# A fused attention and expert kernel: another order of the steps in the attention slot

## The chip, the cores and the metric

One core of a Trainium2 chip. Five engines work side by side, each through its own instructions in order: TensorE (PE, matrix products into the PSUM banks), VectorE (DVE), ScalarE (ACT), GpSimd (POOL) and SyncE (SP, which here issues DMA transfers). They meet through semaphores. The metric is device time of one execution in microseconds (us), lower is better.

## The reference

64 images of 25 patches are projected to 256 columns and set ahead of 77 text rows, so N = 102 tokens an image. Then, all in float32:

```
h  = concat(patches @ W, txt)                       # 64 x 102 x 256
xn = layernorm(layernorm(h)) * ln_w + ln_b          # q, k from xn, v from layernorm(h)
q, k = l2norm per head (16 heads of 16)
res  = sigmoid((q k^T - 0.29514) * 15) * (q.gq) * (k.gk)
h  = h + (res @ v) @ Wo + bo
x2 = layernorm(h)
h  = h + top2_of_8_experts(x2)   # softmax gates, capacity by rank in the list of tokens
```

Each expert is 256 -> 1024 -> 256 with a gelu. A token's place in its expert is its rank among the tokens that chose it.

## The kernel before

Three stages stand one after another: `prepare_and_tokenise` (to about 43 us), `fusion_attention` (to about 715) and `expert_tiles` (to the end). The change lies in the second.

**Slots.** The attention stage takes images in pairs, 32 of them, in a pipeline of 42 slots written out one after the other. In slot s it normalises the rows of pair s, projects pair s - 2 (p), scores and sums pair s - 3 (a), applies the output product to pair s - 4 (o) and the router to pair s - 5 (r). Every fourth slot (`CHOOSE_AT`) chooses experts for the last four pairs; the one after it (`PLACE_AT`) turns ranks into places, and GpSimd then scatters them with 16 indirect DMAs. Each engine runs its own function `slot(s, k, ok)`, and the order inside it is the order of the lines.

**TensorE in a slot.** `turn(0)` transposes q and k of image 0 (L617); `project_qk(0)` (L661, L583); `scores(a, 0, 0)` (L631); the output product (L685, L589); `scores(a, 0, 1)`; `project_qk(1)`; `turn(1)`; `collapse(a, 0)`, which turns the gates (L643) and sums the context (L651); `scores(a, 1, 0)`; the transposes of x2 (L577); `project_v(0)`; `scores(a, 1, 1)`; the router; `project_v(1)`; `collapse(a, 1)`; the transposes of the normalised rows x1 (L577); in a choosing slot the ranks (L596). A context lies in one bank, so `collapse(a, 1)` waits until VectorE has multiplied context 0 into `cT` (L955, semaphore c_ready).

**VectorE in a slot.** Norm sums and variances, then one inverse square root for all of the slot (`inverse_sqrt`, a guess at L129 and three Newton rounds of three steps, L131 to L133, each waiting for the one ahead), interleaved step by step with the chain that chooses (`route`) or places (`place`) by `in_turn`. After it: logits, the shift of x2, norm of q and k of image 0 (L940), `cT` of image 0, norm of image 1, and x1 (L1060).

**ScalarE in a slot.** Copies and squares out of PSUM, four sigmoids (`resonance`, L760), then at the end the cast of a chunk of expert weights (L816), x2 (L784), the gates of context 1 (L769) and the high part of the turned x1 (L826).

**SyncE in a slot.** Weight chunk into the single buffer `w_stage` (L554), rows out (L557), h a second time (L542), h for two slots on (L542, L543, after x1), x2 rows (L565).

## Time and profile before

| what | value |
|---|---|
| median of 3 runs | 1399.67 us (1395.63 to 1401.66) |
| the profiled execution | 1407.9 us, span 1406.1 us |
| mean granted TensorE clock | 0.899 |
| busy in the span: PE, DVE, ACT, POOL | 89%, 61%, 42%, 31% |
| attention slots with pairs 1 to 30 in `turn(0)` | 92.75 to 669.91 us |

A share of busy time is a mean over stages, so the stage of the change is read by itself. A matmul that runs at half clock counts as busy for twice as long: busy and granted clock have to be read together. In a timeline row, the bracket at the end is how long the engine stood before the instruction, and who released it.

### The profile page before, as it was taken

To read this page: it belongs to the slowest core of one execution; us is meant where nothing else is said; L and a number is where in the kernel's file an instruction comes from. 1 tells how busy PE (TensorE), PEld (TensorE's weight loads), DVE (VectorE), ACT (ScalarE), POOL (GpSimd) and SP (SyncE) were. 2 spreads that over 40 slices of the span, in tenths; PEclk is the share of its full clock that TensorE was granted. 3 is DMA by queue.
4 is the path that set the end of the run, shared out by engine and by line. 5 is a ranking of instruction groups with operands and counts; after the bars stand their busy time and mean duration, and the time that the engine had idled before them with its cause. 6 is when DMAs were issued, how large, how long until landed. Compare 5 with 4: busy or idle time off the path is not lost. (4 is left out here: it accounts for less than half of the span.)

```text
span 1406.1 us, 37628 instructions
## 1 busy us (share of the span) xinstructions
PE 1251.8 (89%) x12445; PEld 1033.5 (74%) x12446; DVE 860.1 (61%) x2777; ACT 584.7 (42%) x1185; POOL 438.7 (31%) x357
## 2 busy tenths in 40 slices
PE   7389999999899999999705999999999999999986
PEld 5267777777677777777604888888888888888865
DVE  6767767867666677776462555555555555555553
ACT  4246555555454555555202333333333333333332
POOL 0000005040220505040352444444544444444432
PEclk9789889989888898899556999999999999999998
DMA  8212222233232423221101223322232222232222
GB/s 266 88 61 79 79 67 63 81 67 80 55 77 67 74 74 62 80 62 40 23 7 24 47 45 46 47 45 45 45 49 49 47 46 45 45 49 45 42 38 27
DMA packets 78749, 83.63 MB, mean 59 GB/s; under 512 B 26067, under 2 KB 69011, under 8 KB 78646
## 3 DMA queue, kind: packets, MB, share of 16 engines
q1 hardware_dynamic: 51718, 51.80, 14.0%
q0 software_dynamic: 25120, 28.80, 13.2%
q8 instruction: 67, 1.10, 0.3%
q10 hardware_dynamic: 1808, 1.64, 0.3%
q14 instruction: 36, 0.29, 0.1%
HBM read 51.74 MB, written 30.38 MB: 58 GB/s over the span
## 5 line engine op out<-in xcount | busy, mean ns | idle before, releaser
L1238 ACT ACTIVATE act_f<-bH,b 128x256 f32<-128x256 f32 (+1 forms) x472 | 190.1, 454 | 392.7 <-PE bH L1215 384.6
L847 POOL DMA_INDIRECT table_rows<-entry,slot_i x128 | 143.5, 1121 | 552.0 <-DVE entry L929 321.2
L1215 PE MATMUL bH<-xT,w_ffn_hi 128*128 128x256 bf16 (+1 forms) x1888 | 297.4, 266 | 1.7 <-DVE xT L1274 1.7
L1155 POOL DMA_INDIRECT out_rows<-y,to_id x109 | 180.1, 1652 | 308.1 <-DVE y L1291 155.0
L1280 DVE CAST act_hi<-act_f 128x512 bf16<-128x512 f32 (+1 forms) x236 | 96.6, 409 | 264.1 <-ACT act_f L1238 263.8
L1215 PE MATMUL bH<-xT,w_ffn_lo 128*128 128x256 bf16 (+1 forms) x944 | 247.2, 266 | 0.0
L1202 PE MATMUL bY<-w_ffn_hi,act_hi 128*128 x872 | 238.6, 274 | 0.4
L1202 PE MATMUL bY<-w_ffn_hi,act_lo 128*128 x872 | 238.3, 273 | 0.0
L1202 PE MATMUL bY<-w_ffn_lo,act_hi 128*128 x872 | 238.2, 273 | 0.0
L1215 PEld LDWEIGHTS bH<-xT,w_ffn_hi 128*128 x1888 | 176.9, 98 | 25.0 <-issue 2.3
L760 ACT ACTIVATE sig<-bS,sig_bias 102x816 f32<-102x816 f32 x128 | 120.4, 940 | 126.2 <-PE bS L631 126.1
L1281 DVE TENSOR_TENSOR act_lo<-act_f,act_hi 128x512 bf16<-128x512 f32 (+1 forms) x236 | 153.8, 652 | 8.1
L1164 POOL DMA_INDIRECT x<-xln_rows,from_id x109 | 110.0, 1009 | 56.0 <-issue 38.0
L631 PE MATMUL bS<-qkT 16*102 16x102 f32 x1024 | 103.6, 278 | 4.4 <-ACT sig L760 3.5
L631 PEld LDWEIGHTS bS<-qkT 16*102 16x102 f32 x1024 | 71.5, 171 | 41.7 <-issue 32.3
L1215 PEld LDWEIGHTS bH<-xT,w_ffn_lo 128*128 x944 | 92.6, 98 | 9.7
L1202 PEld LDWEIGHTS bY<-w_ffn_hi,act_hi 128*128 128x128 bf16 x872 | 85.4, 98 | 16.8 <-issue 5.7
L583 PE MATMUL bQK<-w_hi,x1T 128*102 128x512 bf16 x256 | 94.1, 456 | 0.0
L631 PE MATMUL bS<-odd_qT,qkT 32*102 32x102 f32 x1024 | 93.3, 256 | 0.0
L1202 PEld LDWEIGHTS bY<-w_ffn_lo,act_hi 128*128 128x128 bf16 x872 | 85.6, 98 | 10.1
L1202 PEld LDWEIGHTS bY<-w_ffn_hi,act_lo 128*128 128x128 bf16 x872 | 85.6, 98 | 9.6
L1187 PE MATMUL bX<-consts,x 128*128 128x128 f32 x218 | 35.1, 281 | 55.7 <-DMA x<-xln_rows,from_id 47.6
(207 smaller groups left out, 2127.3 us busy)
## 6 DMA issues: line engine op xcount, KB each, us to landing
w_stage<-in_w_ffn SPq DMA_DIRECT2D x32, 512.0 KB
out_rows<-h SPq DMA_DIRECT2D x32, 204.0 KB
xln_rows<-x SPq DMA_DIRECT2D x32, 204.0 KB
h<-in_txt SPq DMA_DIRECT2D x32, 154.0 KB
h_again<-in_txt SPq DMA_DIRECT2D x32, 154.0 KB
pat<-in_patches SPq DMA_DIRECT2D x12, 384.0 KB, 5.3
table_rows<-entry,slot_i POOLq DMA_INDIRECT x128
x<-xln_rows,from_id POOLq DMA_INDIRECT x109, 2.8
```

The source lines that it names most:

```text
L583: mm = nc.tensor.matmul(out, x1T[:, at, b, x, kc, :], w[:, kc, cols], start=first and i == 0, stop=i == len(parts) - 1, skip_group_check=n ...
L631: mm = nc.tensor.matmul(bS[0:N, u, (2 * c + odd) * N:(2 * c + odd + 1) * N], qkT[rows, b, KC + c, :], (odd_qT if odd else qkT)[rows, b, c, ...
L760: nc.scalar.activation(sig[0:N, b, half].rearrange("n u j t -> n u (j t)"), bS[0:N, :, 0:4 * N], ACT.Sigmoid, bias=sig_bias[0:N, :], scale ...
L847: nc.gpsimd.indirect_dma_start(dram["table"], bass.IndirectOffsetOnAxis(ap=slot_i[0:N, PAIR * first + b, i:i + 1], axis=0), entry[0:N, PAI ...
L1155: nc.gpsimd.indirect_dma_start(dram["out"], bass.IndirectOffsetOnAxis(ap=to_id[:, k % 2, h:h + 1], axis=0), y[:, k % 2, h], None, compute_ ...
L1164: nc.gpsimd.indirect_dma_start(x[:, k % 2, h], None, dram["xln"], bass.IndirectOffsetOnAxis(ap=from_id[:, k % 2, h:h + 1], axis=0)).then_i ...
L1187: mm = nc.tensor.transpose(x_ps[:, c, h * P:(h + 1) * P], x[:, (k - UP) % 2, h, c * P:(c + 1) * P], m.ident_f)
L1202: mm = nc.tensor.matmul(out, a[:, at, f, rows], rhs, start=False, stop=f == FC - 1 and w is m.w_ffn_lo)
L1215: mm = nc.tensor.matmul(bH[b][:, f * TILE:f * TILE + P * row_parts(u)], lhs, xT[:, at, p, kc, 0:P * row_parts(u)], start=i == 0, stop=i == ...
L1238: ins = nc.scalar.activation(act_f[:, 2 * b + f, cols], bH[b][:, f * TILE:f * TILE + P * row_parts(u)], ACT.Gelu, bias=m.b1[:, bass.ds(e * ...
L1280: st.do(v.tensor_copy(act_hi[:, at, part, cols], act_f[:, part, cols]))
L1281: v.tensor_tensor(act_lo[:, at, part, cols], act_f[:, part, cols], act_hi[:, at, part, cols], ALU.subtract).then_inc(q["act_ready"], 1)
```

## The change

Seven moves, all in the attention stage:

1. VectorE makes `cT` of image 0 as a third chain among the Newton rounds (`first_context`, five empty turns first), not after the norm of q and k. The chains in `in_turn` each wait for their own last step, no longer for all steps of a round.
2. The transposes of x1 run in the next slot behind `project_qk(0)`; ScalarE's high part and VectorE's low part move with them.
3. The ranks go to the next slot behind `scores(a, 0, 0)` and write the bank of the second projection, bQK1, in place of bKT. Their reading moves with them, and `project_qk(1)` waits for it.
4. x2 and the weight cast move between ScalarE's first two sigmoids; x2 is made a slot later. The gates of context 1 move to the start of ScalarE's next slot.
5. `w_stage` gets two buffers, `h_again` goes from two to one and is loaded one pair later.
6. On VectorE the logits copy stands behind the norm of image 0, and x1 ahead of the norm of image 1.
7. The bf16 copy of the identity, which nothing reads, is gone.

```diff
-    left = list(chains)
+    left = [(chain, 0) for chain in chains]
     while left:
-        left = [chain for chain in left if next(chain, None) is not None]
-        steps.settle()
+        going = []
+        for chain, last in left:
+            if last:
+                steps.eng.wait_ge(steps.sem, steps.base + last)
+            if next(chain, None) is not None:
+                going.append((chain, steps.n))
+        left = going
...
-                    if late(s, 1):
-                        sp.wait_ge(q["w_hi_ready"], s)
-                        sp.wait_ge(q["w_lo_ready"], s)
-                    sp.dma_start(w_stage[:], dram["w_ffn"][bass.ds(s, 1)].rearrange("o p c -> p (o c)")).then_inc(q["w_loaded"], 16)
+                    if late(s, 2):
+                        sp.wait_ge(q["w_hi_ready"], s - 1)
+                        sp.wait_ge(q["w_lo_ready"], s - 1)
+                    sp.dma_start(w_stage[:, s % 2], dram["w_ffn"][bass.ds(s, 1)].rearrange("o p c -> p (o c)")).then_inc(w_loaded[s % 2], 16)
                 if ok(OUT, SLOTS):
                     sp.wait_ge(q["h2_ready"], o + 1)
                     sp.dma_start(rows_of(dram["out"], o), h2[0:N, o % 2]).then_inc(out_stored[o % 2], 16)
-                if ok(OUT - 2, SLOTS):
-                    load(h_again, o + 2, h_again_loaded)
+                if ok(OUT - 1, SLOTS):
+                    load(h_again, o + 1, q["h_again_loaded"])
+                if ok(OUT + 1, SLOTS):
+                    sp.wait_ge(q["x2_ready"], o)
+                    sp.dma_start(rows_of(dram["xln"], o - 1), x2[0:N]).then_inc(q["xln_stored"], 16)
                 if ok(-2, SLOTS):
                     sp.wait_ge(q["x1_ready"], s + 1)
-                    load(h, s + 2, h_loaded)
-                if ok(OUT, SLOTS):
-                    sp.wait_ge(q["x2_ready"], o + 1)
-                    sp.dma_start(rows_of(dram["xln"], o), x2[0:N]).then_inc(q["xln_stored"], 16)
+                    load(h[:, s % 2], s + 2, h_loaded[s % 2])
...
+                    if b == 1 and k == PLACE_AT and ok(PLACE, SLOTS):
+                        pe.wait_ge(q["pos_read"], s - 1 - ROUTE)
...
+                if ok(1, SLOTS):
+                    pe.wait_ge(q["x1_ready"], s)
+                    if ok(ROUTE + 1, SLOTS):
+                        pe.wait_ge(q["lg_read"], r)
+                    transposes(x1, q["x1T_done"])
                 if has_a:
                     scores(a, 0, 0)
+                if k == PLACE_AT and ok(PLACE, SLOTS):
+                    pe.wait_ge(q["masks_ready"], s - 1 - ROUTE)
+                    pe.wait_ge(q["qn_ready"], 2 * min(p, SLOTS))
+                    ranks()
...
-                if ok(0, SLOTS):
-                    pe.wait_ge(q["x1_ready"], s + 1)
-                    if has_r:
-                        pe.wait_ge(q["lg_read"], r + 1)
-                    elif late(s, 1):
-                        pe.wait_ge(q["x1T_lo"], s)
-                    transposes(x1, q["x1T_done"])
-                if k == CHOOSE_AT and ok(PLACE - 1, SLOTS):
-                    pe.wait_ge(q["masks_ready"], s - ROUTE)
-                    pe.wait_ge(q["qkT_ready"], 2 * a + 2 if has_a else 2 * SLOTS)
-                    ranks()
...
+                if has_o:
+                    keep_gates(o, 1)
                 if has_a:
                     keep_turned(0)
                 if has_p:
                     squares_of(0)
+                if ok(1, SLOTS):
+                    act.wait_ge(q["x1T_done"], s)
+                    if late(s, 3):
+                        act.wait_ge(q["v_done"], 2 * (s - 1) - 2)
+                    nc.scalar.copy(x1T[:, (s - 1) % 2, :, 0], xT_ps).then_inc(q["x1T_hi"], 1)
                 if has_a:
                     resonance(a, 0, 0)
+                if ok(OUT + 1, SLOTS):
+                    keep_x2(0)
+                    keep_x2(1)
+                if ok(0, SLOTS):
+                    act.wait_ge(w_loaded[s % 2], 16 * (s // 2 + 1))
+                    nc.scalar.copy(m.w_ffn_hi[:, bass.ds(s, 1)].rearrange("p o c -> p (o c)"), w_stage[:, s % 2]).then_inc(q["w_hi_ready"], 1)
+                if has_a:
                     resonance(a, 0, 1)
                 if has_p:
                     squares_of(1)
...
                     resonance(a, 1, 1)
                 if has_p:
                     keep_v(1)
-                if ok(0, SLOTS):
-                    act.wait_ge(q["w_loaded"], 16 * (s + 1))
-                    nc.scalar.copy(m.w_ffn_hi[:, bass.ds(s, 1)].rearrange("p o c -> p (o c)"), w_stage[:]).then_inc(q["w_hi_ready"], 1)
-                if has_o:
-                    keep_x2(0)
-                    keep_x2(1)
-                if has_a:
-                    keep_gates(a, 1)
-                if ok(0, SLOTS):
-                    act.wait_ge(q["x1T_done"], s + 1)
-                    if late(s, 2):
-                        act.wait_ge(q["v_done"], 2 * s - 2)
-                    nc.scalar.copy(x1T[:, s % 2, :, 0], xT_ps).then_inc(q["x1T_hi"], 1)
...
+                def first_context():
+
+                    for _ in range(5):
+                        yield True
+                    gate_collapse(a, 0)
...
+                if k == PLACE_AT and ok(PLACE, SLOTS):
+                    read_ranks(s - 1 - ROUTE)
+                if ok(1, SLOTS):
+                    dve.wait_ge(q["x1T_hi"], s)
+                    v.tensor_tensor(x1T[:, (s - 1) % 2, :, 1], xT_ps, x1T[:, (s - 1) % 2, :, 0], ALU.subtract).then_inc(q["x1T_lo"], 1)
...
+                if has_a:
+                    chains.append(first_context())
                 st.settle()
                 in_turn(st, *chains)
-                if has_r:
-                    if k == CHOOSE_AT and ok(PLACE - 1, SLOTS):
-                        dve.wait_ge(q["ex_ready"], s - ROUTE)
-                    dve.wait_ge(q["lg_done"], r + 1)
-                    at = slice(PAIR * ((k - ROUTE) % RING), PAIR * ((k - ROUTE) % RING + 1))
-                    v.tensor_copy(logits[0:N, at], lg_ps[0:N, :].rearrange("n (b e) -> n b e", e=E)).then_inc(q["lg_read"], 1)
                 if ok(0, SLOTS) or has_p or has_o:
                     dve.wait_ge(q["inv_ready"], s + 1)
                 if has_o:
...
                     st.mark(v.tensor_tensor(ln_scale[0:N], now[:, NV1:NR2], now[:, NR2:NCOLS], ALU.mult))
                 if has_p:
                     normalise(0)
-                if has_a:
-                    gate_collapse(a, 0)
-                if has_p:
-                    normalise(1)
+                if has_r:
+                    if k == CHOOSE_AT and ok(PLACE - 1, SLOTS):
+                        dve.wait_ge(q["ex_ready"], s - ROUTE)
+                    dve.wait_ge(q["lg_done"], r + 1)
+                    at = slice(PAIR * ((k - ROUTE) % RING), PAIR * ((k - ROUTE) % RING + 1))
+                    v.tensor_copy(logits[0:N, at], lg_ps[0:N, :].rearrange("n (b e) -> n b e", e=E)).then_inc(q["lg_read"], 1)
                 if ok(0, SLOTS):
                     st.settle()
                     if late(s, 1):
...
                     for b in range(PAIR):
                         ins = v.tensor_scalar(x1[0:N, b], h[0:N, s % 2, b], mv[0:N, 0, b, 0:1], ln_scale[0:N, b:b + 1], ALU.subtract, ALU.mult)
                     ins.then_inc(q["x1_ready"], 1)
-                if k == CHOOSE_AT and ok(PLACE - 1, SLOTS):
-                    read_ranks(s - ROUTE)
+                if has_p:
+                    normalise(1)
```

(x2 in `keep_x2` is now that of pair o - 1, with the inverse roots of the slot before.)

**ScalarE, from the last sigmoid of a plain slot into the next slot.** Names: `sig` a sigmoid, `vg` values and gates, `w_ffn_hi` the weight cast, `x<-h` x2, `cg` gates of a context, `x1T` turned norm rows, `qkT` turned q and k, `qk_sq` squares. Before:

```order
L760 ACTIVATE sig<-bS,sig_bias 102x816
L752 COPY vg<-bV 102x288
L816 CAST w_ffn_hi<-w_stage 128x1024
L784 ACTIVATE x<-h,x_shift,inv 102x256 x2
L769 COPY cg<-bC 128x204
L826 CAST x1T<-bT 128x2x204
L744 COPY qkT<-bKT 128x408
L745 ACTIVATE odd_qT<-bKT,consts 128x204
L776 ACTIVATE qk_sq<-bQK 102x512
L760 ACTIVATE sig<-bS,sig_bias 102x816 x2
L776 ACTIVATE qk_sq<-bQK 102x512
L744 COPY qkT<-bKT 128x408
```

Now:

```order
L761 ACTIVATE sig<-bS,sig_bias 102x816
L753 COPY vg<-bV 102x288
L770 COPY cg<-bC 128x204
L745 COPY qkT<-bKT 128x408
L746 ACTIVATE odd_qT<-bKT,consts 128x204
L777 ACTIVATE qk_sq<-bQK 102x512
L801 CAST x1T<-bT 128x2x204
L761 ACTIVATE sig<-bS,sig_bias 102x816
L786 ACTIVATE x<-h,x_shift,inv 102x256 x2
L809 CAST w_ffn_hi<-w_stage 128x1024
L761 ACTIVATE sig<-bS,sig_bias 102x816
```

The weight cast and both x2 have left the slot's end and stand between the first and the second sigmoid; the cast of the norm rows stands ahead of the first.

**VectorE, the end of the inverse root of a plain slot.** Names: `inv`, `inv_t` the Newton steps, `cT` context 0 times its gates, `qn` normalised q and k, `x_shift` for x2, `x<-h` the norm rows x1. Before:

```order
L132 SCALAR_TENSOR_TENSOR inv_t<-inv_t,squares 102x70
L133 SCALAR_TENSOR_TENSOR inv<-inv_t,inv 102x70
L1038 COPY logits<-bT 102x16
L1044 SCALAR_TENSOR_TENSOR x_shift<-mv,inv 102x2
L1047 TENSOR_TENSOR ln_undo<-inv,squares 102x2
L1048 TENSOR_TENSOR ln_scale<-inv 102x2
L940 TENSOR_TENSOR qn<-bQK,inv 102x512
L955 TENSOR_TENSOR cT<-bC,cg 128x204
L940 TENSOR_TENSOR qn<-bQK,inv 102x512
L1060 TENSOR_SCALAR x<-h,mv,ln_scale 102x256 x2
```

Now:

```order
L137 SCALAR_TENSOR_TENSOR inv_t<-inv_t,squares 102x70
L958 TENSOR_TENSOR cT<-bC,cg 128x204
L138 SCALAR_TENSOR_TENSOR inv<-inv_t,inv 102x70
L136 TENSOR_TENSOR inv_t<-inv 102x70
L137 SCALAR_TENSOR_TENSOR inv_t<-inv_t,squares 102x70
L138 SCALAR_TENSOR_TENSOR inv<-inv_t,inv 102x70
L1051 SCALAR_TENSOR_TENSOR x_shift<-mv,inv 102x2
L1054 TENSOR_TENSOR ln_undo<-inv,squares 102x2
L1055 TENSOR_TENSOR ln_scale<-inv 102x2
L943 TENSOR_TENSOR qn<-bQK,inv 102x512
L1063 COPY logits<-bT 102x16
L1069 TENSOR_SCALAR x<-h,mv,ln_scale 102x256 x2
```

`cT` has moved from behind the first norm to behind the sixth of ten steps; the logits copy, which waits for the router's product, from ahead of the first norm to behind it.

**SyncE's queue, from the rows out of one slot to the weight chunk of the next**, with the semaphores waited for. Before:

```order
L557 DMA out_rows<-h 102x2x256 [waits h2_ready]
L542 DMA h_again<-tok_rows 25x2x256
L543 DMA h_again<-in_txt 77x2x256
L542 DMA h<-tok_rows 25x2x256 [waits x1_ready]
L543 DMA h<-in_txt 77x2x256
L565 DMA xln_rows<-x 102x2x256 [waits x2_ready]
L554 DMA w_stage<-in_w_ffn 128x1024 [waits w_lo_ready,w_hi_ready]
```

Now:

```order
L561 DMA out_rows<-h 102x2x256 [waits h2_ready]
L546 DMA h_again<-tok_rows 25x2x256
L547 DMA h_again<-in_txt 77x2x256
L566 DMA xln_rows<-x 102x2x256 [waits x2_ready]
L546 DMA h<-tok_rows 25x2x256 [waits x1_ready]
L547 DMA h<-in_txt 77x2x256
L558 DMA w_stage<-in_w_ffn 128x1024 [waits w_lo_ready,w_hi_ready]
```

The chunk's load stood behind the store of x2 and the reading of the one buffer (in the middle of the slot); it now stands right behind the loads of h, which wait for x1, and the x2 store stands ahead of them.

## Rows read from the trace of the kernel before

**Rows 1.** The page, TensorE's granted clock in 40 equal slices, tenths of full speed
```profile
PEclk9789889989888898899556999999999999999998
```

**Rows 2.** Windows: us; busy us of PE, PEld, DVE, ACT, POOL; clock, DMA share, GB/s
```profile
92.75:669.91 577.16, 540.10 (x6004) 418.76 (x6003) 410.82 (x1520) 318.40 (x581) 108.92 (x96) 0.87 0.28 70
...
242.50:258.90 16.40, 15.71 (x200) 12.38 (x198) 12.82 (x44) 10.50 (x20) 1.07 (x1) 1.00 0.30 85
...
397.33:416.01 18.68, 17.99 (x200) 14.19 (x198) 12.81 (x44) 10.69 (x19) 0.00 (x0) 0.87 0.36 84
...
374.00:397.00 23.00, 21.27 (x236) 16.46 (x237) 15.49 (x51) 12.65 (x23) 17.71 (x16) 0.82 0.38 62
```

**Rows 3.** The waits of 92.75 to 669.91: us in total, times, longest us
```profile
PE bC L643 <- DVE cT L955: 33.1, 29, 2.0
```

**Rows 4.** Timeline of PE, a full-speed slot: start us, us, engine, instruction [idle before <-releaser]
```profile
257.03 0.69 PE L643 MATMUL bC<-consts,gate_q 102*128 102x102 f32 x4 [0.69 <-DVE cT L955]
...
258.49 0.57 PE L577 MATMUL bT<-consts,x 102*128 102x102 f32 x4
...
258.90 0.51 PE L617 MATMUL bKT<-consts,qn 102*128 102x102 f32 x4
```

**Rows 5.** Timeline of VectorE, TensorE and SyncE's queue, end of a plain slot
```profile
407.34 0.20 DVE L129 TENSOR_SCALAR inv<-squares 102x70 int32<-102x70 int32 x1
...
411.30 0.17 DVE L1038 COPY logits<-bT 102x16 f32<-102x16 f32 x1 [1.36 <-PE bT L589]
...
411.62 0.69 DVE L940 TENSOR_TENSOR qn<-bQK,inv 102x512 f32<-102x512 f32 x1
...
412.23 0.36 DVE L955 TENSOR_TENSOR cT<-bC,cg 128x204 f32<-128x204 f32 x1
...
412.64 1.18 PE L643 MATMUL bC<-consts,gate_q 102*128 102x102 f32 x4 [0.69 <-DVE cT L955]
...
413.10 0.73 DVE L1060 TENSOR_SCALAR x<-h,mv,ln_scale 102x256 f32<-102x256 f32 x2
...
414.51 0.33 SPq L565 DMA_DIRECT2D xln_rows<-x  x1
```

**Rows 6.** Timeline of VectorE and TensorE, a choosing slot and its placing slot
```profile
431.42 0.22 DVE L891 TENSOR_TENSOR ex<-logits,top 102x64 f32<-102x64 f32 x1
...
433.52 1.18 PE L643 MATMUL bC<-consts,gate_q 102*128 102x102 f32 x4 [2.00 <-DVE cT L955]
...
436.89 0.31 PE L596 MATMUL bKT<-masks,tri 102*128 102x128 bf16 x1
...
438.30 0.92 PE L617 MATMUL bKT<-consts,qn 102*128 102x102 f32 x4 [0.51 <-issue]
...
451.58 0.20 DVE L129 TENSOR_SCALAR inv<-squares 102x70 int32<-102x70 int32 x1
...
456.42 0.23 DVE L133 SCALAR_TENSOR_TENSOR inv<-inv_t,inv 102x70 f32<-102x70 f32 x1
...
457.92 1.18 PE L643 MATMUL bC<-consts,gate_q 102*128 102x102 f32 x4 [1.72 <-DVE cT L955]
```

**Rows 7.** Timeline of ScalarE, around the second sigmoid of a slot
```profile
394.28 1.05 ACT L816 CAST w_ffn_hi<-w_stage 128x1024 bf16<-128x1024 f32 x1
...
395.23 1.10 ACT L784 ACTIVATE x<-h,x_shift,inv 102x256 f32<-102x256 f32 x2
...
404.13 0.94 ACT L760 ACTIVATE sig<-bS,sig_bias 102x816 f32<-102x816 f32 x1 [2.04 <-PE bS L631]
...
405.68 0.60 ACT L776 ACTIVATE qk_sq<-bQK 102x512 f32<-102x512 f32 x1 [0.61 <-PE bQK L583]
```

**Rows 8.** Timeline of SyncE's queue and ScalarE, the first weight chunk
```profile
43.95 0.37 SPq L554 DMA_DIRECT2D w_stage<-in_w_ffn  x1
...
48.28 1.04 ACT L816 CAST w_ffn_hi<-w_stage 128x1024 bf16<-128x1024 f32 x1 [8.60 <-DMA w_stage<-in_w_ffn]
```

**Rows 9.** DMA issues: count, KB each, median us from issue to landing
```profile
w_raw<-in_w_qk SPq DMA_DIRECT2D x1, 512.0 KB, 6.9
```

More of the change, by code:

```diff
@@ L482, in fusion_attention @@
         x2T = sb("x2T", [P, PAIR, KC, N], F32)
-        w_stage = sb("w_stage", [P, WCH], F32)
+        w_stage = sb("w_stage", [P, 2, WCH], F32)
         logits = sb("logits", [P, GB, E], F32)
@@ L510, in fusion_attention @@
             col_done cg_ready c_ready wo_done h2_ready x2_ready xln_stored x2T_done x2T_ready lg_done
[L511 to L512 removed]
+            lg_read masks_ready pos_done pos_read entry_ready scattered w_hi_ready w_lo_ready dve_steps2
+            pad_zero bias_set ex_ready sg_ready h_again_loaded""".split()
         q = {n: sem(n) for n in names}
         h_loaded = [sem(f"h_loaded{i}") for i in range(2)]
+        w_loaded = [sem(f"w_loaded{i}") for i in range(2)]
         out_stored = [sem(f"out_stored{i}") for i in range(2)]
[L516 removed]
         block = ctx.enter_context(nc.Block())
@@ L541, in load @@
             def load(dst, g, loaded):
-                sp.dma_start(dst[0:N_PATCH, g % 2], tok_of(g)).then_inc(loaded[g % 2], 16)
-                sp.dma_start(dst[N_PATCH:N, g % 2], txt_of(g)).then_inc(loaded[g % 2], 16)
-            load(h, 0, h_loaded)
-            load(h, 1, h_loaded)
+                sp.dma_start(dst[0:N_PATCH], tok_of(g)).then_inc(loaded, 16)
+                sp.dma_start(dst[N_PATCH:N], txt_of(g)).then_inc(loaded, 16)
+            for g in range(2):
+                load(h[:, g], g, h_loaded[g])
             def slot(s, k, ok):
@@ L611, in turn @@
                     pe.wait_ge(q["qn_ready"], n + 1)
-                    if b == 0 and k == PLACE_AT and ok(PLACE, SLOTS):
-                        pe.wait_ge(q["pos_read"], s - 1 - ROUTE)
                     if late(n, 1):
@@ L700, in slot @@
                     pe.wait_ge(q["x2_ready"], r + 1)
-                    if late(s, 1):
-                        pe.wait_ge(q["x1T_lo"], min(s, SLOTS))
+                    pe.wait_ge(q["x1T_lo"], min(s, SLOTS))
                     if late(r, 1):
@@ L1338, in __init__ @@
         self.b1 = sb("b1", [P, E * FC], F32)
-        self.ident = sb("ident", [P, P], BF16)
         self.tri = sb("tri", [P, P], BF16)
```

30 lines of the change are left out of this document (12 added, 18 removed).

## The prediction

> **What bounds the kernel now.** I read the page's slices first: the attention stage (about 45 to 715 us) is the only long part whose granted clock is under full speed [rows 1]. The windows then show why that stage is worth looking at [rows 2]: from 92.75 to 669.91, thirty slots (pairs turned for s = 4 to 33), TensorE is busy 540.10 of 577.16 us, yet its clock is 0.87, a mix of its two levels, 2.4 and 1.2 GHz. A slot there lasts 577.16 / 30 = 19.24 us. One slot in that stretch ran wholly at 2.4 GHz: 242.50 to 258.90, 16.40 us, with 15.71 of them busy. The same work took 18.68 us at 397.33, at a mean clock of 0.87, with no more instructions (200 each). So the stage is TensorE's, and what is lost is 0.7 us of idle in a plain slot and the half-speed stretch that follows it. VectorE (410.82) and ScalarE (318.40) have room.
>
> The waits name the idle [rows 3]: 33.1 us, 29 times, in front of the gate transposes of the slot's last context product (L643), for `cT` (L955). The timeline shows where that comes from [rows 5]: VectorE ends its ten Newton steps at 411.30 - 1.36 = 409.94, waits for the router's product to copy the logits, normalises, and only then makes `cT`; TensorE stands from 411.95 to 412.64. In the slots with the router's chains it stands longer: 2.00 us at 433.52, 1.72 at 457.92, and after the ranks another 0.51 before the turn at 438.30 [rows 6]. The clock falls there: the same gate transposes took 0.69 us at 257.03, at 2.4 GHz, and 1.18 at 412.64, at 1.2 [rows 4, 5].
>
> **The change, part by part.** *First context inside the Newton rounds.* `cT` now follows the sixth Newton step, so about 409.94 - 4 x 0.26 = 408.9 in the slot of rows 5, against 411.95 where TensorE wants it: 3 us early, and the gap goes. Price: 0.36 us inside the chain, which pushes the row norms of q. They are needed by the next slot's turn. TensorE reaches it 1.46 us after the last context product may start (257.03 to 258.49 [rows 4], where the norm-row transposes stood, which leave), so at 413.4 in the plain slot. The norm is ready at 409.94 + 0.36 + 0.32 (from the logits row to the norm, the same small operations) + 0.69 = 411.3: 2 us to spare. In the choosing slot: TensorE 431.52 + 1.46 = 432.98, the norm 431.64 + 0.36 + 0.32 + 0.69 = 433.01. In the placing slot: 457.66 against 456.65 + 1.37 = 458.02 [rows 6]. The looser waits of the two interleaved chains (each now waits for its own last step instead of for both) can only shorten these, so I count 0. If they do not, 0.4 us of wait in one slot in four is next.
>
> *Norm rows turned a slot later.* The transposes (0.41 us, 258.49 to the slot's end at 258.90 [rows 2, 4]) move behind the first projection; the work is equal. Their cover is gone on one side: ScalarE's cast of them now stands ahead of the first sigmoid, and VectorE's low part behind the weight's low part. They are used only a slot later. 0.
>
> *Ranks in the projection's bank.* The sixteen products leave the slot's end, where they cost 1.4 us at half speed (436.89 to 438.30, 0.51 of it a wait), for the middle of the next slot. At 2.4 GHz they are between 0.7 and 1.4; I take 1.0, seven times in the stretch. The second projection waits for their reading, but it comes behind the output product and a score group, about 3 us after the ranks; nothing queues.
>
> *Casts between sigmoids.* ScalarE takes 1.10 us of output norms and 1.05 us of weight cast into a gap of 2.04 us before its second sigmoid; behind that sigmoid are another 0.61 us of idle [rows 7]. The 0.1 to 0.6 us that stick out are covered, if the weight chunk is there. This is the doubtful term, because its load moves too: from the middle of the slot before (it had some 10 us) to behind the wait for the norm rows and the two loads of h at the slot's end.
>
> *The load as a loop.* The load is issued 0.68 us after the norm rows end (414.51 against 413.83 [rows 5], the queue place that the store had). It lands X later; then come the cast 1.05, the sigmoid 0.94, the squares 0.60 [rows 7], 1.06 to the first Newton step (406.28 to 407.34), the chain 2.60, `cT` 0.36, small operations 0.32, the norm 0.69, the norm rows 0.73 [rows 5], and the next load. Sum without X: 9.0 us. No row has X for the new place. From below, the first load of all, also behind two loads of h: issued 43.95, awaited until 48.28, so X = 4.3 [rows 8]. From above, the 512 KB weight load in the opening burst, 6.9 [rows 9]. With 4.3 the loop is 13.3 us, under the 15.7 of a full-speed slot: free. With 6.9 it is 15.9, and 9.0 + 2.5 + 6.9 = 18.4 in a placing slot (chain 456.65 - 451.58 = 5.07 instead of 2.60). I take 4.3 where GpSimd is quiet and 6.9 in its six bursts of sixteen scatters (96 instructions in the stretch [rows 2]), which begin at the end of a placing slot.
>
> *Sum.* Thirty slots at 15.7 and seven rank groups: 478 us against 577.2, 99 us saved at full clock. Per burst, one slot of 18.4 instead of 16.7 and one of 15.9 instead of 15.7: 1.9 us; and a stand like that costs a half-speed stretch, 18.68 - 16.40 = 2.3 us a time, 1.5 times: 5.3 in all, six bursts, 32 us. Gain 67 us. The start (to 92.75), the drain and the expert stage keep their instructions, but for one small copy: 0. The profiled execution took 1407.9 us (span 1406.1 and 1.8 around it), 8.2 above the median of 1399.67 and above the highest run; so 1340.9 for it, **1333 us** as a median.
>
> The Trainium skill (DMA: Bandwidth & Descriptors, "Queues, rings and completion order") says that each DMA engine takes turns between the queues that have work, a packet at a time. By that rule a load beside a busy scatter queue may take up to twice its time; the trace has the engines busy 0.38 of the time in a burst (374 to 397 [rows 2]), so most turns meet no rival, and I leave the sum at 6.9. The next part gives the other sum.
>
> **The rivals.** *The load is never late* (X = 4.3 in the bursts too): gain 99, **1301 us**. For it: the DMA engines are idle more than half the time even in a burst [rows 2]. Against: the load then shares them with sixteen scatters.
>
> *The bursts double the load.* X = 2 x 4.3 = 8.7: loops of 17.7 and 20.2 us, 2.0 + 3.5 lost a burst, with 3.4 of slow clock 8.9, 53 in all: gain 46, **1354 us**. This is what the rule above would make of it.
>
> *The waits go, the clock does not come back.* Any remaining stand of about 0.7 us a slot, say at the turn or at the second scores, would leave the half-speed stretch. Then only the idle returns: 33.1 and seven times 0.51, 37 us: **1363 us**. For it: the clock fell in plain slots after a stand of no more than 0.69. Against: the slot at 242.50 kept it with the same 0.69 [rows 2, 4].
>
> *The wait moves.* The norms come late by as much as `cT` was: 19.2 us slots, **1400 us**. Against: 2 us to spare in a plain slot.
>
> *Slower: the load loop sets every slot.* ScalarE takes its queue in order, so a late chunk holds the second sigmoid, the context, the Newton chain and with it the next load. This decides once 9.0 + X passes 19.24, X = 10.2. At X = 11.5, slots of 20.5, 30 x 1.3 = 38 us lost: **1438 us**. Against: no 512 KB load in the profile took over 6.9.
>
> The Trainium skill (TensorE: Matmul & The Clock Gate, "Architectural detail") calls ScalarE and VectorE strictly first in, first out. That is the mechanism of the last rival; the rows of ScalarE's timeline agree, the second sigmoid starting 2.04 us late only for its own scores [rows 7].
>
> **How the numbers follow.** Forecast 0.42, never late 0.16, doubled 0.11, clock stays low 0.18, wait moves 0.07, slower 0.06. A measurement tells about 0.5%, 7 us, from no change; so faster 0.87, same 0.07, slower 0.06. The range reaches from the second case, with 5 us for a start that may get shorter because the first weight loads no longer wait (ScalarE stood 8.60 us for the first [rows 8]), 1296, to the fourth with 10 us of late loads, 1373.
>
> **What would show it.** Right: the wait for `cT` at the gate transposes gone, plain slots of 15.5 to 16 us with every turn at 0.5 us, granted clock above 0.95 in most slots, and ScalarE waiting for the load of `w_stage` only beside scatter bursts, 1 to 3 us. Wrong: waits for the load in quiet slots, turns waiting for `qn`, or a clock still near 0.87. The forecast falls if plain slots stay above 17 us.

## The result, and the profile after

| | before | after |
|---|---|---|
| median | 1400.03 us (4 runs, 1395.63 to 1401.66) | 1294.42 us (4 runs, 1292.98 to 1300.61) |
| profiled execution, span | 1407.9 us, 1406.1 us | 1294.25 us, 1292.4 us |
| thirty attention slots | 577.16 us | 470.93 us |
| mean granted clock in them | 0.87 | 1.00 |

The change takes 7.3% off: the ratio is 0.9272, with a 95% interval of 0.9247 to 0.9297 (the quotient of the two medians alone is 0.9246). The nearest number of the prediction is that of the rival "the load is never late" (1301 us), not the forecast (1333), and the median lies 1.6 us under the low end of the range, 1296. Of the 113.7 us that the span lost, 577.16 - 470.93 = 106.2 are in the thirty slots, 2.1 ahead of them (they begin at 90.69, not 92.75) and 5.4 behind.

The page's row of granted clock, to be read against [rows 1]: the attention stage, from the fourth slice to the seventeenth, is at full clock.

```profile
PEclk9669999999999999985599999999999999999999
```

Windows after, with the columns of [rows 2]: the thirty slots; one slot without scatters; one beside scatters; the longest.

```profile
90.69:561.62 470.93, 468.43 (x5994) 376.25 (x5991) 400.63 (x1517) 314.12 (x578) 115.23 (x96) 1.00 0.34 85
...
230.37:245.91 15.54, 15.54 (x201) 12.49 (x197) 13.70 (x58) 10.85 (x21) 0.00 (x0) 1.00 0.32 88
199.28:214.82 15.54, 15.54 (x201) 12.49 (x197) 13.80 (x47) 10.45 (x19) 12.18 (x12) 1.00 0.43 91
324.70:341.25 16.55, 15.69 (x201) 12.53 (x198) 14.19 (x47) 10.36 (x19) 13.20 (x12) 1.00 0.42 86
```

TensorE is busy for all of a slot: a plain slot is as long as its 15.54 us of work, and stands only 2.5 us in 470.93. Its busy time fell from 540.10 to 468.43 with almost the same instructions (6004 and 5994; the last of seven groups of ranks now falls behind the thirty slots): nearly all of that is the half-speed matmuls which [rows 2] counted as busy.

The waits of the thirty slots, after (us in total, times, longest). `cT` no longer stands among TensorE's releasers [rows 3]. New are two short waits of its context product for a sigmoid and, in front of ScalarE's cast, the weight chunk's load; VectorE now waits longer for the gates of context 1.

```profile
PE bC L653 <- ACT sig L761: 1.2, 2, 0.7
...
DVE cT L958 <- ACT cg L770: 18.5, 18, 1.8
...
ACT w_ffn_hi L809 <- DMA w_stage<-in_w_ffn: 9.0, 7, 2.0
```

The end of a choosing slot after, timeline of VectorE and TensorE. `cT` is made at 304.70 and wanted at 307.23, 2.2 us after it is done (304.70 + 0.36 = 305.06); the norm ends at 307.07 + 0.68 = 307.75, and the turn starts at 308.67 without a wait. In [rows 6] TensorE stood 2.00 us here.

```profile
302.83 0.20 DVE L134 TENSOR_SCALAR inv<-squares 102x70 int32<-102x70 int32 x1
...
304.70 0.36 DVE L958 TENSOR_TENSOR cT<-bC,cg 128x204 f32<-128x204 f32 x1
...
307.07 0.68 DVE L943 TENSOR_TENSOR qn<-bQK,inv 102x512 f32<-102x512 f32 x1
307.67 0.17 DVE L1063 COPY logits<-bT 102x16 f32<-102x16 f32 x1
307.75 0.73 DVE L1069 TENSOR_SCALAR x<-h,mv,ln_scale 102x256 f32<-102x256 f32 x2
...
307.23 0.67 PE L645 MATMUL bC<-consts,gate_q 102*128 102x102 f32 x4
...
308.67 0.57 PE L619 MATMUL bKT<-consts,qn 102*128 102x102 f32 x4
```

### The profile page after: what moved, and what is told of

It reads as the page before. It is cut to its first block, busy times and chain, and to the rows that moved or that the text cites. A ratio compares the mean times of both kernels' runs of the same rounds, so it can differ in the third digit from the quotient of the medians.

```text
span 1292.4 us, 37747 instructions
## 1 busy us (share of the span) xinstructions
PE 1175.0 (91%) x12445; PEld 987.0 (76%) x12446; DVE 847.6 (66%) x2776; ACT 581.5 (45%) x1185; POOL 444.5 (34%) x357
## 4 chain that ended last, share of the span: by engine, by line
PE 45%; DMA 2%; issue 2%; POOL 1%; DVE 0%; POOLq 0%; ACT 0%; SPq 0%; ACTq 0%; DVEq 0%
PE bY L1211 21%; PE bH L1224 21%; PE bX L1196 2%; DMA out_rows<-y,to_id 1%; DMA x<-xln_rows,from_id 1%; PE bY L1205 1%; POOL out_rows L1164 0%; DVE y L1300 0%; POOL x L1173 0%; DMA tab<-table_rows 0%; POOL b_rows L1158 0%; POOLq L1087 0%; ACT act_f L1247 0%; DVE act_hi L1289 0%; SPq L1128 0%
## 5 line engine op out<-in xcount | busy, mean ns | idle before, releaser
L850 POOL DMA_INDIRECT table_rows<-entry,slot_i x128 | 149.9, 1171 | 433.8 <-DVE entry L932 226.7
L633 PE MATMUL bS<-qkT 16*102 16x102 f32 x1024 | 100.0, 269 | 5.6 <-ACT sig L761 4.1
L633 PEld LDWEIGHTS bS<-qkT 16*102 16x102 f32 x1024 | 68.5, 164 | 30.0 <-issue 17.3
L633 PE MATMUL bS<-odd_qT,qkT 32*102 32x102 f32 x1024 | 90.6, 250 | 0.0
L587 PE MATMUL bQK<-w_hi,x1T 128*102 128x512 bf16 x256 | 79.6, 394 | 0.0
```

What stands on the lines that cost most here:

```text
L587: mm = nc.tensor.matmul(out, x1T[:, at, b, x, kc, :], w[:, kc, cols], start=first and i == 0, stop=i == len(parts) - 1, skip_group_check=n ...
L633: mm = nc.tensor.matmul(bS[0:N, u, (2 * c + odd) * N:(2 * c + odd + 1) * N], qkT[rows, b, KC + c, :], (odd_qT if odd else qkT)[rows, b, c, ...
L850: nc.gpsimd.indirect_dma_start(dram["table"], bass.IndirectOffsetOnAxis(ap=slot_i[0:N, PAIR * first + b, i:i + 1], axis=0), entry[0:N, PAI ...
```

## The experiments

The thirty slots (turns of image 0 for pairs 1 to 30), with their mean granted clock, each from one profile. The runs came from several chips, and each ratio is against the kernel before on the same chip:

| kernel | 30 slots, us | clock | median, us | ratio to before |
|---|---|---|---|---|
| before | 577.16 | 0.87 | 1400.03 | 1 |
| e5 after, more loads | 551.60 | 0.90 | 1377.42 | 0.9878 [0.9786, 0.9969] |
| e3 logits copy alone | 532.50 | 0.93 | 1356.88 | 0.9756 [0.9709, 0.9803] |
| e1 context alone | 523.63 | 0.94 | 1344.26 | 0.9639 [0.9601, 0.9676] |
| e12 both | 510.18 | 0.97 | 1328.61 | 0.9500 [0.9461, 0.9539] |
| e11 both, and x1 earlier | 489.11 | 1.00 | 1315.18 | 0.9406 [0.9368, 0.9444] |
| e2 after, context back | 488.68 | 0.98 | 1309.26 | 0.9387 [0.9355, 0.9419] |
| e7 after, rounds settled | 474.29 | 1.00 | 1296.39 | 0.9275 [0.9213, 0.9338] |
| e6 after, ranks back | 475.57 | 1.00 | 1298.59 | 0.9287 [0.9226, 0.9348] |
| after | 470.93 | 1.00 | 1294.42 | 0.9272 [0.9247, 0.9297] |
| e10 after, cast at the end | 468.25 | 1.00 | 1292.08 | 0.9235 [0.9193, 0.9276] |

### Which of VectorE's moves brings what

**e1**: the kernel before, with context 0 among the Newton rounds and nothing else.

```diff
+                if has_a:
+                    chains.append(first_context())
...
                     normalise(0)
-                if has_a:
-                    gate_collapse(a, 0)
                 if has_p:
                     normalise(1)
```

> Theory (a stand of TensorE at the gate transposes of the last context, and the half-speed stretch behind it, are what was lost; any order without a stand of about 0.5 us gives 15.6 us slots): the kernel before with context 0 among the Newton rounds and nothing else. Plain slots fall to about 15.7 us; choosing and placing slots keep a stand, now at the norm-row transposes behind the longer chains (about 1.4 us) and at the ranks, with the clock falling there: 1340 us, between 1325 and 1355. Rival (the place of the context carries the whole gain): 1300 or less.

1344.26 us, as expected. The wait for `cT` is gone, and a new one stands at the slot's end: the transposes of the norm rows wait for x1, in 27 of the thirty slots. The waits of 92.23 to 615.86:

```profile
PE bT L577 <- DVE x L1066: 22.8, 27, 1.7
```

**e3**: the kernel before, with only the logits copy moved, to behind `cT`.

```diff
-                if has_r:
...
-                    v.tensor_copy(logits[0:N, at], lg_ps[0:N, :].rearrange("n (b e) -> n b e", e=E)).then_inc(q["lg_read"], 1)
                 if ok(0, SLOTS) or has_p or has_o:
...
                     gate_collapse(a, 0)
+                if has_r:
...
+                    v.tensor_copy(logits[0:N, at], lg_ps[0:N, :].rearrange("n (b e) -> n b e", e=E)).then_inc(q["lg_read"], 1)
                 if has_p:
                     normalise(1)
```

> The kernel before with the logits copy moved behind context 0 and nothing else. Theory: the context of a plain slot is then ready at 409.94 + 0.32 + 0.69 + 0.36 = 411.3 of the profile shown, TensorE wants it at 411.95, so plain slots lose their stand and fall to 15.7 to 16.4 us; choosing and placing slots keep theirs: 1365 us, between 1345 and 1380. Rival (only the place among the Newton rounds frees TensorE): 1395 to 1400.

1356.88 us, by the place of one small copy (1392.79 before on that chip). The timeline of VectorE at the end of a plain slot of e3: the first operation after the Newton rounds no longer waits 1.36 us, as the copy did at 411.30 in [rows 5]; when the copy comes, at 242.18, what it waits for is there.

```profile
241.09 0.16 DVE L1038 SCALAR_TENSOR_TENSOR x_shift<-mv,inv 102x2 f32<-102x2 f32 x1 [0.20 <-DVE inv L133]
...
241.91 0.36 DVE L955 TENSOR_TENSOR cT<-bC,cg 128x204 f32<-128x204 f32 x1
242.18 0.17 DVE L1052 COPY logits<-bT 102x16 f32<-102x16 f32 x1
```

The windows of e3: a plain slot is down to 15.66 us, 15.61 of them busy, at full clock.

```profile
228.70:244.36 15.66, 15.61 (x199) 12.39 (x198) 12.71 (x44) 10.38 (x20) 1.07 (x1) 1.00 0.31 89
```

The waits of its thirty slots: the one for `cT` is left in 13.

```profile
PE bC L643 <- DVE cT L955: 21.7, 13, 1.9
```

So in a plain slot the late `cT` was a copy in front of it in VectorE's queue, and either move mends that. Those 13 waits all stand in choosing and placing slots, mostly 1.5 and 1.9 us each: there the router's chains keep VectorE busy longer, and the copy's place does not help. The Trainium skill (TensorE: Matmul & The Clock Gate, "Architectural detail") calls VectorE strictly first in, first out; the rows agree, a copy that waits 1.36 us holding up the norm and `cT`, which need nothing from it.

**e11 and e12**: the kernel before with VectorE's order as changed, TensorE, ScalarE and SyncE as before. e11 moves the context, the logits and x1; e12 leaves x1 behind the norm of image 1. e11 against e1:

```diff
                 in_turn(st, *chains)
-                if has_r:
...
-                    v.tensor_copy(logits[0:N, at], lg_ps[0:N, :].rearrange("n (b e) -> n b e", e=E)).then_inc(q["lg_read"], 1)
...
                     normalise(0)
-                if has_p:
-                    normalise(1)
+                if has_r:
...
+                    v.tensor_copy(logits[0:N, at], lg_ps[0:N, :].rearrange("n (b e) -> n b e", e=E)).then_inc(q["lg_read"], 1)
                 if ok(0, SLOTS):
...
                     ins.then_inc(q["x1_ready"], 1)
+                if has_p:
+                    normalise(1)
```

> The kernel before with VectorE's order of the changed kernel alone: context 0 among the Newton rounds, the logits copy behind the norm of image 0, x1 ahead of the norm of image 1. The norm rows are still turned at the slot's end, the ranks still at the choosing slot's end, the casts at ScalarE's end. By my theory plain slots then have no stand (x1 is ready about 1 us before TensorE turns its rows) and last 15.6 us, and what the moves on TensorE are worth shows in choosing and placing slots alone: x1 is some 0.9 and 1.3 us late there, the ranks still cost their stand of 0.5, and the clock falls behind some of these: 1308 to 1340 us, with waits of the norm-row transposes for x1 in about 14 slots. By the rival, that VectorE's order is all of the change, 1294 to 1300 us.

> The kernel before with two of VectorE's moves: context 0 among the Newton rounds and the logits copy behind the norm of image 0; x1 still behind the norm of image 1, 0.7 us later than in e11. By my theory plain slots stay at 15.6 to 15.9 us, the stands for x1 in choosing and placing slots grow by 0.7 us, some 10 us in all, and more of them drop the clock: 5 to 20 us above e11. By the rival, that the norm rows have room, the same time as e11 within 3 us.

1315.18 and 1328.61 us, both inside what the theory gave. In e11 the norm-row transposes wait for x1 in 12 slots, 11.5 us in all, and the mean clock is 1.00 to two places. In e12, with x1 0.6 us later, the 12 waits come to 18.3 us and the clock to 0.97: so 21.1 us of the slots (510.18 - 489.11) hang on 6.8 us of waiting. The windows of e11: all thirty slots, a choosing slot, its placing slot, a plain slot.

```profile
91.99:581.10 489.11, 472.82 (x6004) 374.59 (x6003) 406.88 (x1520) 313.13 (x581) 113.28 (x96) 1.00 0.34 82
...
301.01:318.60 17.59, 16.32 (x215) 12.96 (x214) 14.97 (x61) 12.07 (x25) 0.00 (x0) 1.00 0.28 80
...
318.60:335.41 16.81, 15.64 (x197) 12.42 (x198) 14.91 (x63) 10.08 (x18) 1.32 (x2) 1.00 0.26 79
...
410.05:425.72 15.67, 15.62 (x199) 12.38 (x197) 12.48 (x44) 10.38 (x19) 8.93 (x8) 1.00 0.41 89
```

TensorE's timeline in e11: what is left stands in choosing and placing slots.

```profile
317.05 0.57 PE L577 MATMUL bT<-consts,x 102*128 102x102 f32 x4 [0.71 <-DVE x L1064]
318.60 0.54 PE L617 MATMUL bKT<-consts,qn 102*128 102x102 f32 x4 [0.51 <-issue]
...
335.01 0.57 PE L577 MATMUL bT<-consts,x 102*128 102x102 f32 x4 [1.17 <-DVE x L1064]
```

None of these three stands is left in the changed kernel: 0.71 and 1.17 are waits for x1, and the norm rows are now turned a slot later; 0.51 goes with the ranks' new bank. From e11 to the changed kernel the thirty slots lose 489.11 - 470.93 = 18.2 us, through all the moves on TensorE, ScalarE and SyncE together; no run makes the move of the norm rows alone. VectorE's order alone brings 577.16 - 489.11 = 88.1 of the 106.2 us (by the medians 1399.70 - 1315.18 = 84.5 on one chip).

**e2**: the changed kernel with context 0 back behind the norm of image 0.

```diff
-                if has_a:
-                    chains.append(first_context())
...
                     normalise(0)
+                if has_a:
+                    gate_collapse(a, 0)
```

> The changed kernel with context 0 back behind the norm of image 0, all else changed. Theory: in plain slots the context is still in time, as the logits copy with its wait no longer stands ahead of it (ready about 13.5 us into the slot, wanted at 14.2); in choosing and placing slots TensorE stands about 1 us and the clock falls: 1335 us, between 1320 and 1355. Rival (the place of the context carries the gain): back to 1380 or more.

1309.26 us, better than the 1320 to 1355 expected. The waits of its thirty slots: TensorE stands for `cT` again, in 12 choosing and placing slots, but under 1 us each.

```profile
PE bC L645 <- DVE cT L958: 6.8, 12, 0.9
```

I had expected stands of about 1 us with a fall of the clock behind them; they are 0.6 us on average, and not each cost the clock. TensorE's timeline in e2, two such stands, the gate transposes behind the first at half speed and behind the second at full:

```profile
266.02 1.18 PE L645 MATMUL bC<-consts,gate_q 102*128 102x102 f32 x4 [0.95 <-DVE cT L958]
...
400.25 0.69 PE L645 MATMUL bC<-consts,gate_q 102*128 102x102 f32 x4 [0.95 <-DVE cT L958]
```

Context 0 among the rounds is thus worth 15 to 18 us beside the other moves (1309.26 against 1294.42, on two chips; 488.68 - 470.93 = 17.8 in the slots), and alone, in e1, 48 (1392.79 to 1344.26 on one chip): the moves partly cure the same wait.

**e7**: the changed kernel with the former rule of `in_turn`, all chains waiting for all of a round's steps.

```diff
-    left = [(chain, 0) for chain in chains]
+    left = list(chains)
     while left:
...
+        left = [chain for chain in left if next(chain, None) is not None]
+        steps.settle()
```

> The changed kernel with the former rule of the norm's chains: all chains wait for all of a round's steps before any goes on, instead of each chain for its own last step. By my theory this is VectorE time alone, and VectorE has slack of about 2 us to the context copy: 1294 to 1298 us, slots still 15.55. By the rival, that the looser waits are what makes the context copy early enough, TensorE stands at the gate transposes again, in choosing and placing slots first, and the time is 1305 us or more.

1296.39 us, against 1294.25 for the changed kernel on the same chip: no difference that these runs can tell. Its trace has five waits of the turn for its norm, 0.4 us each, all behind placing slots, that the changed kernel has not:

```profile
PE bKT L614 <- DVE qn L938: 2.0, 5, 0.4
```

**e8** is the changed kernel on that chip:

> The changed kernel itself on the same chip, to compare the three with: 1292 to 1298 us.

### Ranks

**e6**: the changed kernel with the ranks back at the choosing slot's end, in the bank of the transposed keys.

```diff
-        rank_ps, count_ps = bQK1[:, 0:GB * W], bQK1[:, GB * W:(GB + 1) * W]
+        rank_ps, count_ps = bKT[:, 0:GB * W], bKT[:, GB * W:(GB + 1) * W]
```

The products go behind `collapse(a, 1)` (TensorE), their reading to the end of VectorE's slot, and `turn(0)` waits for it.

> The changed kernel with the ranks back at the end of the choosing slot, in the bank of the transposed keys, so that the next slot's first transposes wait until VectorE has read them. By my theory TensorE stands there 0.5 to 1 us in each of six groups and its clock may fall behind some of these stands: 1300 to 1318 us, with low stretches of the clock only behind choosing slots. By the rival, that this order is worth nothing beside the other three, 1292 to 1297 us.

1298.59 against 1294.25 us, just under the 1300 to 1318 expected; the runs of the two overlap (1296.89 to 1300.16, and 1288.85 to 1300.80), so that the times alone do not tell them apart. TensorE's timeline in e6: the products, then the stand in front of the turn. It is the 0.51 of [rows 6]; the clock stays at full speed behind it, and the mean clock is 1.00.

```profile
308.81 0.23 PE L600 MATMUL bKT<-masks,tri 102*128 102x128 bf16 x1
308.87 0.58 PE L600 MATMUL bKT<-masks,ones 102*128 102x112 bf16 x15
309.97 0.54 PE L621 MATMUL bKT<-consts,qn 102*128 102x102 f32 x4 [0.51 <-issue]
```

### The weight chunk's load

X is the time from the issue of the load to its landing. In the changed kernel, timeline of ScalarE, SyncE's queue, TensorE and GpSimd: a quiet slot (the placing slot from 308.67), then two slots beside the burst of scatters that begins at 324.04, and a late cast of another burst.

```profile
313.94 1.04 ACT L809 CAST w_ffn_hi<-w_stage 128x1024 bf16<-128x1024 f32 x1
...
332.07 1.04 ACT L809 CAST w_ffn_hi<-w_stage 128x1024 bf16<-128x1024 f32 x1 [2.00 <-DMA w_stage<-in_w_ffn]
...
347.29 1.04 ACT L809 CAST w_ffn_hi<-w_stage 128x1024 bf16<-128x1024 f32 x1 [0.67 <-DMA w_stage<-in_w_ffn]
...
474.30 1.05 ACT L809 CAST w_ffn_hi<-w_stage 128x1024 bf16<-128x1024 f32 x1 [1.90 <-DMA w_stage<-in_w_ffn]
...
309.22 0.36 SPq L558 DMA_DIRECT2D w_stage<-in_w_ffn  x1
...
326.23 0.36 SPq L558 DMA_DIRECT2D w_stage<-in_w_ffn  x1
...
341.13 0.36 SPq L558 DMA_DIRECT2D w_stage<-in_w_ffn  x1
...
334.10 0.91 PE L653 MATMUL bC<-sig,v_pad 102*32 102x102 f32 x32 [0.66 <-ACT sig L761]
...
324.04 1.07 POOL L850 DMA_INDIRECT table_rows<-entry,slot_i  x1 [38.60 <-DVE entry L932]
```

In the quiet slot the cast runs 4.72 us after the issue without a wait, so X is at most that. In the burst X is 332.07 - 326.23 = 5.84 and 347.29 - 341.13 = 6.16. The cast waits for the load in seven of the thirty slots; six of these loads took 5.0 to 6.2 us and one, issued at 466.75, 474.30 - 466.75 = 7.55. From the late cast at 332.07 to the next issue pass 341.13 - 332.07 = 9.06 us: the 9.0 of the prediction's loop. The cast waits 2.00, TensorE 0.66, and the next slot is no longer than 15.55.

**e5**: the changed kernel with up to 1 MB of further loads a slot, issued just ahead of the chunk's load.

```diff
+                    if s:
+                        sp.wait_ge(q["extra_loaded"], extra_until(s))
+                    for i, dst in enumerate(extra(s)):
+                        sp.dma_start(dst, dram["w_ffn"][s, :, (i % 2) * (WCH // 2):(i % 2 + 1) * (WCH // 2)]).then_inc(q["extra_loaded"], 16)
                     sp.dma_start(w_stage[:, s % 2], dram["w_ffn"][bass.ds(s, 1)].rearrange("o p c -> p (o c)")).then_inc(w_loaded[s % 2], 16)
...
+                    if s >= 4:
+                        act.wait_ge(q["extra_loaded"], extra_until(s - 3))
                     act.wait_ge(w_loaded[s % 2], 16 * (s // 2 + 1))
```

> The changed kernel with up to 1 MB of further loads in each slot, issued on the same queue just ahead of the chunk's 512 KB (they fill parts of chunks that are four and eight slots from being cast; the result is the same). My prediction had the weight chunk's load as a loop: issue, landing after X, cast, buffer free, next issue, so that a slot lasts at least 9.0 us + X. In the changed kernel X is 4.2 to 4.6 us in quiet slots and 5 to 6.2 in bursts, so the loop would lie under the 15.55 us of TensorE's slot almost everywhere. With three times the bytes ahead of each cast X should be 9 to 14 us. By the loop theory slots grow to 18 to 23 us until the extra loads run out, and the kernel to 1350 to 1450 us, with waits of the weight cast for its chunk in every slot. By the rival, that loads are taken up by other slack and cost TensorE nothing, slots stay at 15.55 and the time at 1292 to 1300 us.

1377.42 us. Timeline of SyncE's queue, ScalarE and TensorE in quiet slots of e5 (the first extra load of a slot, the cast, a product that waits):

```profile
110.05 0.36 SPq L568 DMA_DIRECT2D w_ffn_hi<-in_w_ffn  x1
...
126.86 0.36 SPq L568 DMA_DIRECT2D w_ffn_hi<-in_w_ffn  x1
...
118.00 1.04 ACT L822 CAST w_ffn_hi<-w_stage 128x1024 bf16<-128x1024 f32 x1 [2.91 <-DMA w_stage<-in_w_ffn]
134.69 1.04 ACT L822 CAST w_ffn_hi<-w_stage 128x1024 bf16<-128x1024 f32 x1 [2.14 <-DMA w_stage<-in_w_ffn]
...
120.03 0.91 PE L664 MATMUL bC<-sig,v_pad 102*32 102x102 f32 x32 [1.57 <-ACT sig L772]
```

From the first extra load to the cast 118.00 - 110.05 = 7.95 us, from the cast to the next issue 8.86, from cast to cast 16.69. Four such slots lie between the casts at 101.26 and 167.65, 16.6 us each; the window of e5 that shows them runs 0.35 us further:

```profile
101.26:168.00 66.74, 61.91 (x779) 49.14 (x778) 51.37 (x179) 41.31 (x76) 0.00 (x0) 1.00 0.46 143
```

So the loop is real: the slot is some 9 us and the time of the loads as soon as that exceeds TensorE's 15.55. Quiet slots mostly came out shorter than the 18 to 23 I expected, because three times the bytes took 7.95 us and not 9 to 14. The loop is not all that e5 shows: seven slots last 21 to 27 us, at a mean clock of 0.72 to 0.79, four of them beside a burst. On average they are 24.55 us long and TensorE is busy 21.07 of them, against 15.55 in a plain slot, so that half-speed matmuls lengthen them more than idle time does.

**e4 and e10**: the changed kernel with the weight cast back at the end of ScalarE's slot, behind `keep_v(1)`; run twice (e4, e10), the second time on one chip with the changed kernel (**e9**).

```diff
                     keep_x2(1)
-                if ok(0, SLOTS):
-                    act.wait_ge(w_loaded[s % 2], 16 * (s // 2 + 1))
-                    nc.scalar.copy(m.w_ffn_hi[:, bass.ds(s, 1)].rearrange("p o c -> p (o c)"), w_stage[:, s % 2]).then_inc(q["w_hi_ready"], 1)
...
                     keep_v(1)
+                if ok(0, SLOTS):
+                    act.wait_ge(w_loaded[s % 2], 16 * (s // 2 + 1))
+                    nc.scalar.copy(m.w_ffn_hi[:, bass.ds(s, 1)].rearrange("p o c -> p (o c)"), w_stage[:, s % 2]).then_inc(q["w_hi_ready"], 1)
```

> The changed kernel with the weight cast back at the end of ScalarE's slot, so that its load has about ten more microseconds. Theory (late loads cost TensorE next to nothing, below 2.5 us in the thirty slots): ScalarE's waits for the load vanish from the stretch and the time stays at 1294, between 1288 and 1298. Rival (the load loop sets the length of the slots beside a scatter burst, as the prediction had it): 1285 or less.

> The changed kernel, timed in the same call as the next one: 1292 to 1298 us.

> The changed kernel with the weight chunk's cast at the end of ScalarE's slot, the same file as e4_cast_at_end. By my theory the cast between the sigmoids has about 1.2 us less from the load's issue than the cast at the end, so that it waits in bursts of loads and passes up to 2 us on to the sigmoid and TensorE: with it at the end slots stay at 15.55 and 16.03, no wait of the cast stands in the attention stage, and the time is 2 to 7 us under the changed kernel's. By the rival, that e4's 3 us were the scatter between chips, the two agree within 1 us.

e4 took 1288.09 us (ratio 0.9245, 0.9218 to 0.9272), where before took 1392.79. Side by side, the changed kernel took 1296.61 (1293.82 to 1310.54, six runs) and e10 1292.08 (1290.50 to 1292.78, six runs): 4.5 us apart, every run of the one under every run of the other. The thirty slots of e10 in its windows hold no idle time to speak of, and the cast waits for its load in none of them:

```profile
88.96:557.21 468.25, 467.93 (x5995) 376.28 (x5991) 400.20 (x1517) 314.67 (x579) 115.70 (x96) 1.00 0.34 85
```

The weight cast between the sigmoids is thus a part of the change that costs: 470.93 - 468.25 = 2.7 us in these slots (468.25 in both of its profiles, 469.80 to 471.34 in three of the changed kernel), a little more than the 2.5 that e4 allowed late loads. Both x2 stay between the sigmoids in e4 and e10. The cast at the end has not 1.2 us more from the issue of its load, as the expectation says, but some 9: it comes 13.1 to 15.0 us after the issue in these slots, against 4.7 to 7.6. The changed kernel with the weight cast left at the end is, by a little, the fastest of the kernels here.

## Why the prediction was right and where it was not

**What bounds the stage: right.** TensorE's idle and the half-speed stretches behind it were the loss. With the idle gone the clock is at full speed in all thirty slots, and the gain at full clock, put at 99 us, is 577.16 - 468.25 = 108.9 where no load is late (e10).

**Context inside the rounds: right, with half its credit elsewhere.** The wait for `cT` is gone, and `cT` has 2.2 us to spare even in a choosing slot. But the prediction, which saw the copy's wait in [rows 5], gave the move of that copy no price. e3 shows that this move alone brings 577.16 - 532.50 = 44.7 us in the slots, and 1392.79 - 1356.88 = 35.9 by the medians of one chip; the profiled execution of before was a long one.

**Spare of the turn: right in the plain slot, and the looser waits were worth more than the 0 they were counted at.** The turn was to have 2 us to spare in a plain slot, to come out even in choosing slots and to be 0.36 us late in placing slots. A plain slot has 1.9 (norm done at 354.93, turn at 356.80). The choosing slot has 308.67 - 307.75 = 0.9, its placing slot 0.3 (norm done at 324.40, turn at 324.70), and no turn waits. In e7, with the former waits, the turn behind a placing slot is 0.4 us late, which is what the prediction's sum gave; so there it is the looser waits that make it punctual.

**Norm rows, counted at 0: missed.** The prediction looked at the cover of the transposes and not at what they wait for. Once `cT` no longer stops TensorE, they wait for x1 (22.8 us in e1, 0.71 and 1.17 a group in e11). With the move this stand is gone; the trace of before did not show it, because the wait for `cT` stood ahead of it.

**Ranks, seven times 1.0 us: six times half of that.** A placing slot is 16.03 us (308.67 to 324.70), a plain one 15.55: 0.48 us. The seventh group of ranks, at 668.5 before, now runs at 564.0, behind the thirty slots.

**Plain slots, 15.7 us: 15.55.** Thirty times 0.15 are 4.5 us; the ranks make another 7.0 - 6 x 0.48 = 4.1.

**Late loads, 32 us: the step that failed.** They cost 2.7 us (after against e10). The loop is there, with the sum of 9.0 us that the prediction gave it (9.06 here, 8.86 in e5), and once it did set a slot: from the issue at 466.75 to the next at 483.14 pass 16.39 us, in a slot of 16.45. Three terms were wrong.

The largest was the clock: each stand of a late load was to cost 2.3 us of slow clock, one and a half times in each of six bursts, some 21 of the 32 us. The longest stand that a late load left on TensorE was 0.66 us, and the clock stayed at 1.00 in all three profiles of the changed kernel. That it could have fallen is shown by e5, where longer stands of the same kind did come with a fall.

The second was the slot of 18.4 us, which put the long chain of a placing slot and a late load into one round of the loop. The load of a placing slot is issued at the slot's start (309.22) and its burst begins at the slot's end (324.04), as the prediction itself says of the bursts; so the late load meets the chain of the next slot, which is a plain one. The long chain is also 1.5 us longer than a plain one and not 2.5 (from the first step's start to the last's, 323.07 - 318.80 against 353.70 - 350.89).

The third was X, taken as 6.9 us in two slots a burst from the only 512 KB load with a row of its own, which ran in the crowded opening. It was 5.84 and 6.16 in the burst shown, and over 6.9 in one of the seven loads that the cast waited for. So 18.4 and 15.9 us a burst became 16.55 and 15.55 here, and no slot beside a burst is longer than 16.55.

That the time stands next to the 1301 us of "the load is never late" is in part luck. That rival had X at 4.3 in the bursts, and there the loads were late: seven casts waited 9.0 us in all, and it cost little.

The Trainium skill (DMA: Bandwidth & Descriptors, "Queues, rings and completion order") lets each DMA engine take turns between its queues by packet; as an estimate from that, a load beside scatters could take up to twice its time. The rows show 5.84 and 6.16 beside a burst, and 7.55 at most, against at most 4.72 in a quiet slot: slower beside scatters, but no load reached the 8.7 us of the rival that doubled it.

**Start and end, 0: not contradicted.** The profiles differ by 2.1 us at the start and 5.4 behind the thirty slots. But one kernel differs as much from profile to profile: the changed kernel begins its slots at 90.69, 92.27 (e8) and 90.40 us (e9) and takes 730.8, 731.3 and 734.8 us behind them. Before took 736.2, in a long execution, and e1, the kernel before with one move, 729.0. No run shows that the change shortened either end.

Together: 39.0 us too little gain in the slots (29.3 loads, 4.5 plain slots, 4.1 ranks, and 1.1 for the first and the last slot, which are 14.83 and 15.19 us long) and 7.4 outside are, but for rounding, the 46.6 us between 1340.9 and the profiled 1294.25. By the medians the miss is 38.6 us, 1333 against 1294.42: the 8.2 us that the prediction took off for the long execution of before have no counterpart after.

## What to carry to other kernels

When an engine waits for a product late in another's queue, look first at what stands ahead of it in that queue and waits for something unrelated: moving one copy of 0.17 us was worth 45 us of these slots, 36 by the medians. A wait that is removed uncovers the next one, so ask of every later consumer when its input is ready, not only whether its work is covered. And a loop through a DMA binds only if its whole sum passes the slot: take the landing time from a slot like the one in question, and give the consumer its late place in the queue if it costs nothing.

## What the hardware showed beyond expectation

The clock does not follow the length of a single stand. In the kernel before, a stand of 0.69 us was met with half speed at 412.64 and not at 257.03 [rows 4, 5]. In e2 two stands of 0.95 us had either outcome, at 266.02 and 400.25. In e5, four slots in a row held 66.74 - 61.91 = 4.8 us of idle, one stand being 1.57 us long, at a granted clock of 1.00; the slot from 160.17 to 181.28, whose longest stand was 0.77 us, had a mean clock of 0.77. What decides was not taken apart here; what the runs show is that the changed order, with nearly no stand, kept 2.4 GHz throughout.
